# Attention peaks by a plain maximum instead of a fused mask-add and maximum, operands held once

## The edit

In the slots VectorE no longer adds the mask to the peak scores: a peak chunk is one quarter of the keys (401) for both heads of the pair, and a plain maximum over it writes two values, one for each head. If the mask isn't zero, TensorE adds it to the peak chunk with two more fp32 products, in the masked branch alone. The 40 chunks ahead of the branch keep the fused form. Each query and key operand is now held once, head 0 in rows 0 on and head 1 in rows 64 on, where it was held for each head in both places; the copies that made the second place go. Two loads of the scan of the mask are issued earlier, the loads of the third pair's operands go ahead of those of the next batch, GpSimd's fills of two operands move to VectorE, and a few waits are added for the mask's loads. The ORDER strings stay.

```diff
-MCH = 2 * LT * GROUPS * 2
+QUARTERS = 4
+MCH = LT * GROUPS * QUARTERS
...
+def first_chunk_of(k):
+
+    return k // 16, k // 4 % 4, k // 2 % 2, k % 2
+
+
 def chunk_of(k):
 
-    return k // 16, k // 4 % 4, k // 2 % 2, k % 2
+    return k // 16, k // 4 % 4, k % 4
...
-        q_op = [[sb(f"q_op{p}_{u}", [P, QC], BF16) for u in range(2)] for p in range(PAIRS)]
-        k_op = [[sb(f"k_op{p}_{u}", [P, S], BF16) for u in range(2)] for p in range(PAIRS)]
+        q_op = [sb(f"q_op{p}", [P, QC], BF16) for p in range(PAIRS)]
+        k_op = [sb(f"k_op{p}", [P, S], BF16) for p in range(PAIRS)]
...
-        peaks = sb("peaks", [P, 2, 2 * LT * GROUPS, 2])
+        peaks = sb("peaks", [P, 2, 2, GROUPS, LT, QUARTERS])
...
-                for tile in (0, TILE):
-                    eng.dma_start(k_op[0][u][tile + row:tile + row + n * HD, :], k_part[64 + u * HD:64 + (u + 1) * HD, 0:n, :])\
-                        .then_inc(slot_loaded[0], 16)
+                eng.dma_start(k_op[0][TILE * u + row:TILE * u + row + n * HD, :], k_part[64 + u * HD:64 + (u + 1) * HD, 0:n, :])\
+                    .then_inc(slot_loaded[0], 16)
...
             def load_maskT(b, part):
+
+                if b > 0:
+                    sp.wait_ge(maskT_loaded[part], (1 + part) * 16 * b)
...
-                            sp.dma_start(q_op[p][u][row:row + n * HD, half * HALF:(half + 1) * HALF],
+                            sp.dma_start(q_op[p][TILE * u + row:TILE * u + row + n * HD, half * HALF:(half + 1) * HALF],
                                          q_part[a:a + HD, qpart:qpart + 1, :].to_broadcast([HD, n, HALF]))\
                               .then_inc(slot_loaded[p], 16)
...
-                        sp.dma_start(k_op[p][u][row:row + n * HD, :], k_part[src:src + HD, 0:n, :])\
+                        sp.dma_start(k_op[p][TILE * u + row:TILE * u + row + n * HD, :], k_part[src:src + HD, 0:n, :])\
                           .then_inc(slot_loaded[p], 16)
-
-                sp.wait_ge(slot_loaded[p], loads(p, b) + FIRST_LOADS)
-                go(sp)
-                for u in range(2):
-                    for op in (q_op[p][u], k_op[p][u]):
-                        sp.dma_start(op[TILE:TILE + TERMS, :], op[0:TERMS, :]).then_inc(slot_loaded[p], 16)
...
             load_first()
-            for p in range(1, 2):
+            for p in range(1, PAIRS - 1):
 
                 sp.wait_ge(pads_ready[p], 1)
                 load_slot(0, p)
             load_x(1)
             load_maskT(0, 0)
             load_maskT(0, 1)
-            for p in range(2, PAIRS - 1):
-                sp.wait_ge(pads_ready[p], 1)
-                load_slot(0, p)
...
-            def peak_chunk(b, p, k, mod, use):
-                lt, g, u, half = chunk_of(k)
+            def peak_product(out, p, u, lt, g, c, start=True):
+                col, s0 = (g * LT + lt) * P, c * MB
+                return nc.tensor.matmul(out, lhsT=q_op[p][TILE * u:TILE * u + PAD, col:col + P],
+                                        rhs=k_op[p][TILE * u:TILE * u + PAD, s0:s0 + MB + 1], start=start, stop=True)
+
+            def first_chunk(p, k, mod, use):
+
+                lt, g, u, half = first_chunk_of(k)
                 if k == 0:
-                    pe.wait_ge(slot_loaded[p], loads(p, b + 1))
+                    pe.wait_ge(slot_loaded[p], LOADS)
                 pm_free(use)
                 for h in range(2):
-                    s0 = (2 * half + h) * MB
-                    col = (g * LT + lt) * P
-                    last = nc.tensor.matmul(PM[mod][:, h, 0:MB + 1], lhsT=q_op[p][u][TILE * h:TILE * h + PAD, col:col + P],
-                                            rhs=k_op[p][u][TILE * h:TILE * h + PAD, s0:s0 + MB + 1], start=True, stop=True)
+                    last = peak_product(PM[mod][:, h, 0:MB + 1], p, u, lt, g, 2 * half + h)
+                last.then_inc(pm_ready, 1)
+
+            def peak_chunk(b, p, k, mod, use, with_mask):
+
+                lt, g, c = chunk_of(k)
+                if k == 0:
+                    pe.wait_ge(slot_loaded[p], LOADS * (b + 1))
+                if with_mask and (k % (MCH // LT) == 0 or use == MCH + FIRST_LEAD):
+
+                    pe.wait_ge(mask_loaded[lt], 16 * (b + 1))
+                pm_free(use)
+                if with_mask:
+                    for u in range(2):
+                        nc.tensor.matmul(PM[mod][:, u, 0:MB + 1], lhsT=ident_f[:], rhs=mask_sb[:, lt, c * MB:c * MB + MB + 1],
+                                         start=True, stop=False)
+                for u in range(2):
+                    last = peak_product(PM[mod][:, u, 0:MB + 1], p, u, lt, g, c, start=not with_mask)
                 last.then_inc(pm_ready, 1)
...
-                nc.tensor.matmul(bank[0:n, :], lhsT=k_op[p][u][TILE * u:TILE * u + ROWS, st * P:st * P + n],
-                                 rhs=q_op[p][u][TILE * u:TILE * u + ROWS, half * HALF:(half + 1) * HALF],
+                nc.tensor.matmul(bank[0:n, :], lhsT=k_op[p][TILE * u:TILE * u + ROWS, st * P:st * P + n],
+                                 rhs=q_op[p][TILE * u:TILE * u + ROWS, half * HALF:(half + 1) * HALF],
...
+                    if k % 2:
+                        scan_load(k // 2)
                 else:
                     take_v(0, k, PX[n % 3], n)
 
             load_first_k(act, 1)
-
-            act.wait_ge(q_first, FIRST_Q)
-            go(act)
-            for u in range(2):
-                act.dma_start(q_op[0][u][TILE:TILE + TERMS, :], q_op[0][u][0:TERMS, :]).then_inc(slot_loaded[0], 16)
-            for n in range(SCAN_RING):
+            for n in range(2, SCAN_RING):
                 scan_load(n)
             for n in range(SCANS):
...
         def _(dve):
-            def peak_chunk(b, p, k, mod, use):
-                lt, g, u, half = chunk_of(k)
-                pair = PAIRS * b + p
-                if k == 0 and pair >= 2:
-
-                    dve.wait_ge(max_done, pair - 1)
-                if k % (MCH // 2) == 0:
-                    dve.wait_ge(mask_loaded[lt], 16 * (b + 1))
+            def first_chunk(p, k, mod, use):
+
+                lt, g, u, half = first_chunk_of(k)
+                if p == 0 and k % (MCH // LT) == 0:
+                    dve.wait_ge(mask_loaded[lt], 16)
                 dve.wait_ge(pm_ready, use + 1)
                 go(dve)
                 m = mask_sb[:, lt, 2 * half * MB:2 * half * MB + 2 * MB]
                 twice = bass.AP(m.tensor, m.offset, [list(m.ap[0]), [MB, 2], [1, MB + 1]])
                 nc.vector.tensor_tensor_reduce(out=masked[:, mod], in0=PM[mod][:, :, 0:MB + 1], in1=twice, scale=1.0,
                                                scalar=LOWEST, op0=ALU.add, op1=ALU.max,
-                                               accum_out=peaks[:, p % 2, (u * GROUPS + g) * LT + lt, half:half + 1])\
+                                               accum_out=peaks[:, p, u, g, lt, 2 * half:2 * half + 1]).then_inc(pm_taken, 1)
+                if k == MCH - 1:
+                    reduce_pair(p, use)
+
+            def reduce_pair(pair, use):
+
+                dve.wait_ge(pm_taken, use + 1)
+                nc.vector.tensor_reduce(neg_max[:, pair % 2, :], peaks[:, pair % 2].rearrange("p u g t c -> p (u g t) c"),
+                                        axis=AX.X, op=ALU.max, negate=True).then_inc(max_done, 1)
+
+            def peak_chunk(pair, k, mod, use):
+                lt, g, c = chunk_of(k)
+                if k == 0:
+
+                    dve.wait_ge(max_done, pair - 1)
+                dve.wait_ge(pm_ready, use + 1)
+                nc.vector.tensor_reduce(peaks[:, pair % 2, :, g, lt, c], PM[mod][:, :, 0:MB + 1], axis=AX.X, op=ALU.max)\
                     .then_inc(pm_taken, 1)
                 if k == MCH - 1:
                     if pair >= 2:
 
                         dve.wait_ge(max_split, 4 * (pair - 1))
-
-                    dve.wait_ge(pm_taken, use + 1)
-                    nc.vector.tensor_reduce(neg_max[:, p % 2, :], peaks[:, p % 2], axis=AX.X, op=ALU.max,
-                                            negate=True).then_inc(max_done, 1)
+                    reduce_pair(pair, use)
...
+            def pads(p):
+                nc.vector.memset(k_op[p][:], 1.0).then_inc(pads_ready[p], 1)
+
             for p in range(2):
-                for u in range(2):
-                    last = nc.vector.memset(k_op[p][u][:], 1.0)
-                last.then_inc(pads_ready[p], 1)
+                pads(p)
+            nc.vector.memset(peaks[:], LOWEST).then_inc(peaks_ready, 1)
+            dve.wait_ge(peaks_ready, 1)
             split_q(dve, nc.vector, 0, PROJECTION.index(("Q", 1)))
             for h, c in enumerate((1, 3)):
                 split_k(dve, nc.vector, 0, h, PROJECTION.index(("KV", c)))
+            for p in range(2, PAIRS):
+                pads(p)
             for k in range(MCH):
-                peak_chunk(0, 0, k, k % 2, k)
+                first_chunk(0, k, k % 2, k)
             for k in range(FIRST_LEAD):
...
```

(28 more changed lines are left out.)

## The program it belongs to

```python
q = (hidden_state @ Wq + bq).reshape(b, l, 8, 4, 8).transpose(0, 2, 3, 1, 4)
k = (encoder_hidden_state @ Wk + bk).reshape(b, s, 8, 8).transpose(0, 2, 1, 3)
v = (encoder_hidden_state @ Wv + bv).reshape(b, s, 8, 8).transpose(0, 2, 1, 3)
scores = jnp.einsum('bkgld,bksd->bkgls', q, k) * (1.0 / jnp.sqrt(8))
scores = scores + encoder_attention_mask[:, :, None, :, :]
attn = jax.nn.softmax(scores, axis=-1)
out = jnp.einsum('bkgls,bksd->bkgld', attn, v)
out = out.transpose(0, 3, 1, 2, 4).reshape(b, l, 256) @ Wo + bo
x = out + hidden_state
mu, var = jnp.mean(x, axis=-1, keepdims=True), jnp.var(x, axis=-1, keepdims=True)
return (x - mu) * jax.lax.rsqrt(var + 1e-6) * gamma + beta
```

## Baseline

| | before |
|---|---|
| median of 3 runs | 1176.71 us |
| profiled execution: time / span | 1177.03 / 1175.2 us |
| TensorE busy | 1089.6 us (93%) |
| VectorE busy | 1010.1 us (86%) |
| ScalarE busy | 983.6 us (84%) |
| GpSimd busy | 263.6 us (22%) |
| mean granted TensorE clock | 0.959 |
| DMA, total | 94.43 MB, mean 80 GB/s |

### One profiled run, no edit

One profiled execution on the slowest core, in us unless ns is written; L12 is line 12 of the kernel. 1 busy time (PEld: TensorE's weight loads), 2 busy tenths in 40 slices (PEclk: granted clock), 3 DMA queues, 4 the chain that ended last, 5 costly groups with the idle time before them and its releaser, 6 DMA issues.

```text
span 1175.2 us, 29548 instructions
## 1 busy us (share of the span) xinstructions
PE 1089.6 (93%) x10984; PEld 376.2 (32%) x10984; DVE 1010.1 (86%) x2199; ACT 983.6 (84%) x1850; POOL 263.6 (22%) x445
## 2 busy tenths in 40 slices
PE   4447999999999999999999999999999999998995
PEld 2012333333333333333333333333333333332332
DVE  6767799988999999998999899999999899999911
ACT  1466789988998889988999789988999789988894
POOL 4000241035101341024211351015210351012000
PEclk8558899999999999999999999999999999999997
DMA  5992024220342124220342215320242214220000
GB/s 173 323 303 52 18 66 137 67 57 21 86 128 66 50 66 138 67 62 17 74 137 64 58 37 163 71 60 18 66 138 68 63 24 113 68 60 21 3 2 11
DMA packets 58387, 94.43 MB, mean 80 GB/s; under 512 B 10681, under 2 KB 44481, under 8 KB 58241
## 3 DMA queue, kind: packets, MB, share of 16 engines
q1 hardware_dynamic: 51312, 70.86, 24.0%
q10 hardware_dynamic: 3728, 14.67, 3.7%
q0 software_dynamic: 3200, 6.98, 1.8%
HBM read 57.71 MB, written 2.10 MB: 51 GB/s over the span
## 4 chain that ended last, share of the span: by engine, by line
PE 74%; DVE 11%; issue 8%; DMA 5%; ACT 1%; ACTq 1%; POOL 0%; DVEq 0%; POOLq 0%
PE PO L587 32%; PE PM L550 17%; PE PX L579 16%; DVE masked L862 8%; DMA probs<-in_mask_flat 4%; PE PX L527 4%; PE PX L610 1%; PE PX L631 1%; PE PX L516 1%; DVE peaks L862 1%; DMA bkv_sb<-in_bkv 1%; ACT probs L793 1%; PE PX L538 1%; ACT probs L757 1%; PE PM L561 0%
## 5 line engine op out<-in xcount | busy, mean ns | idle before, releaser
L862 DVE CUSTOM_DVE_ANT_1 masked<-PM,mask_sb 128x802 bf16<-128x802 f32 x1024 | 964.0, 989 | 90.0 <-PE PM L550 77.8
L793 ACT ACTIVATE probs<-PX 128x512 f32<-128x512 f32 (+1 forms) x1664 | 886.3, 595 | 73.0 <-PE PX L579 63.9
L587 PE MATMUL PO<-probs,v_op 128*32 128x256 f32 x6656 | 518.0, 391 | 0.5 <-ACT o_sb L763 0.5
L550 PE MATMUL PM<-k_op,q_op 48*128 48x401 bf16 x2048 | 364.2, 346 | 47.4 <-DVE peaks L862 25.9
L579 PE MATMUL PX<-q_op,k_op 51*128 51x512 bf16 (+1 forms) x1664 | 344.5, 386 | 10.1 <-POOL flag L986 9.1
L587 PEld LDWEIGHTS PO<-probs,v_op 128*32 128x32 f32 x6656 | 139.0, 108 | 215.4 <-issue 149.4
L550 PEld LDWEIGHTS PM<-k_op,q_op 48*128 48x128 bf16 x2048 | 101.1, 94 | 303.9 <-DVE peaks L862 184.9
L579 PEld LDWEIGHTS PX<-q_op,k_op 51*128 51x128 bf16 (+1 forms) x1664 | 112.9, 95 | 187.4 <-ACT probs L793 155.0
L977 POOL TENSOR_TENSOR att<-oq_sb,recip 128x128 f32<-128x128 f32 x32 | 12.9, 404 | 446.1 <-DVE recip L898 446.1
L862 DVE DVE_READ_ACCUMULATOR2_ANT peaks<- 128x1 f32 x1024 | 84.8, 83 | 0.0
L947 POOL CAST max_part<-neg_max 128x16 bf16<-128x16 f32 x32 | 6.3, 196 | 271.0 <-DVE neg_max L872 271.0
(11 more groups left out here) (70 smaller groups left out, 343.4 us busy)
## 6 DMA issues: line engine op xcount, KB each, us to landing
probs<-in_mask_flat ACTq DMA_DIRECT2D x16, 800.5 KB, 12.3
ctxT_sb<-in_ctxT SPq DMA_DIRECT2D x24, 400.0 KB, 8.0
k_op<-k_op SPq DMA_DIRECT2D x62, 150.1 KB
maskT_sb<-in_maskT SPq DMA_DIRECT2D x8, 896.0 KB, 6.3
mask_sb<-in_maskN POOLq DMA_DIRECT2D x8, 800.5 KB, 7.4
mask_sb<-in_maskN SPq DMA_DIRECT2D x8, 800.5 KB, 4.8
q_op<-q_op SPq DMA_DIRECT2D x62, 96.0 KB
maskT_sb<-in_maskT SPq DMA_DIRECT2D x8, 640.0 KB
```

The lines of the kernel that those rows point to most:

```text
L550: last = nc.tensor.matmul(PM[mod][:, h, 0:MB + 1], lhsT=q_op[p][u][TILE * h:TILE * h + PAD, col:col + P], rhs=k_op[p][u][TILE * h:TILE * h ...
L587: last = nc.tensor.matmul(PO[32 * j:32 * j + VW, a:a + L], lhsT=v_op[p][0:n, st, j % 2, :], rhs=probs[0:n, ring, j, a:a + L], start=st == ...
L793: nc.scalar.activation(probs[0:n, (ST * p + st) % PRING, half * 2 + u, :], PX[use % 3][0:n, :], ACT.Exp).then_inc(px_taken, 1)
L862: nc.vector.tensor_tensor_reduce(out=masked[:, mod], in0=PM[mod][:, :, 0:MB + 1], in1=twice, scale=1.0, scalar=LOWEST, op0=ALU.add, op1=AL ...
```

## On the chip

Faster: a run takes 2.8% less time than it did.

The changed kernel takes 1144.4 us (median of 4 runs, 1143.52 to 1145.16), beside 1177.05 us before: a ratio of 0.972, 95% interval 0.9699 to 0.9741. It is 32.7 us faster. The forecast was 1165 us with a range from 1143 to 1176: the direction was right and the range held the time, but the gain was forecast at 12 us and was nearly three times as large.

A forecast was written before the change was run, and what follows sets the result against it. It took TensorE, VectorE and ScalarE as nearly tied in the steady part and the mask scan's loads as the start's chain. 1176.7 - 5 (steady chunks) - 7 (start) = 1164.7 us; predicted 1165 us, range 1143 to 1176.

The forecast's parts named there:

- 5 us in the slots: Steady peak chunks: 10 ns saved on each of some 980, half of it kept, gives 5 us.
- The plain maximum is hardly shorter than the fused operation: VectorE's steady peak chunks: new reduce 150 + 835 = 985 ns, against 989 ns for the fused add-and-maximum.
- Ten nanoseconds saved on each chunk: VectorE, some 980 steady chunks: dropping the 83 ns accumulator read, mostly overlapped already, and the extra wait instruction saves 10 ns each.
- Only half would be kept: Steady part: TensorE's waits for VectorE and ScalarE nearly equal (38.0, 38.9 us of 280), so ScalarE takes back half.
- TensorE's work is unchanged: Peak products without a mask: still two 401-column products per chunk on the two row tiles, as before.
- The start gains 7 us: Mask scan, 30 to 80 us: earlier loads and no copies could free 8 us; VectorE's first chunks leave 7.
- The way to the other side: Steady chunks: plain reduces don't overlap, 985 ns instead of 940, costing 22 us less the start's 7: 1192 us; slower 0.12.

## Review

### Why the prediction had the direction right and the gain too small

The change made the kernel 32.7 us faster (1177.05 to 1144.4 us, ratio 0.972), where 12 us were forecast: 5 us in the slots and 7 us at the start. The slots gained most: 16.4 us over 28 of the 32 (938.0 to 921.6 us). The main cause there is the handover of a peak chunk from TensorE to VectorE, lengthened by a no-operation that stood between VectorE's wait and its operation and that the change left out. Putting it back into the changed kernel cost 8.3 us (1152.69 us), 6.9 of them in those 28 slots; taking it alone out of the kernel before gained 11.3 us (1178.15 to 1166.87 us).

- **The plain maximum is hardly shorter than the fused operation: right.** It was put at 985 ns; it took 987, and the fused one 989. Whoever expects a gain from the plain operation because it does less finds almost none in its duration.
- **Ten nanoseconds saved on each chunk, for the accumulator read and the no-operation together: this step failed.** For a chunk that follows another at once it is right: start to start fell from 0.915 to 0.904 us. But the no-operation's price isn't in that, nor in busy time: it comes due when VectorE waits for TensorE. A waiting chunk began 0.49 us behind the start of its products with it and 0.39 us without, ten times the figure of the forecast. With two PM buffers each such delay returns as a later release: TensorE's wait for VectorE was 38.0 us of 280 before, 25.9 after, and 34.6 with the no-operation put back alone. The forecast had 5 us kept in the slots; 16.4 us over 28 x 32 = 896 chunks is 18 ns on each.
- **Only half would be kept, since ScalarE is nearly tied: the share was about right, the reason not.** TensorE's wait for VectorE fell by 12.1 us of 280, and the slots got shorter by 4.9 us of 280, some 40%. But the wait for ScalarE rose by 1.1 us only (38.9 to 40.0); more went into waits without a releaser in the profile (23.8 to 28.6 us ahead of the peak products).
- **TensorE's work is unchanged, two products per chunk on two row tiles: right in the slots, wrong ahead of them.** In the 40 first chunks both products lie in one row tile and cover 0.85 us instead of 0.52, at a granted clock of 0.50. It cost nothing, since TensorE then waited 6.9 us for GpSimd to tell whether the mask is zero.
- **What is left of the slots' gain** depends on the side from which it is counted. With the no-operation put back the 28 slots took 928.5 us, 9.5 less than the 938.0 before; without it on both sides a batch took 131.7 us with the whole change and 132.1 to 132.3 without, 3 to 5 us over 28 slots. That the two differ fits the no-operation itself costing less ahead of the plain maximum: 0.06 us at a waiting chunk (0.45 to 0.39) against 0.10 ahead of the fused operation. Why it does is open. The copies' traffic isn't the rest, since with the copies put back the slots took 922.0 instead of 921.6 us. The 11 ns from chunk to chunk fit it: on the some 540 chunks that follow at once they are an estimated 6 us of VectorE's time, part of it kept. No run isolates them from the other grouping of the products and the mask's waits.
- **The start gains 7 us: the size was right, the reason half right.** The first exponential came 7.2 us earlier (84.2 to 77.0 us). The scan did get shorter, by 12.1 us (its last step on ScalarE ended at 82.0 us before and 69.9 after), but only 7.2 of them could be used: now GpSimd binds the start, by a 7.86 us gap ahead of its sum across partitions. So the two scan loads issued earlier, which brought the scan forward by 5.2 us (75.1 to 69.9), gave nothing in the time: with them late again the kernel took 1144.33 us. The copies weigh little on the scan: put back, they moved its end by 2.3 us (69.9 to 72.2), and the first exponential came at 90.7 us there because they held up the first pair's products. The remaining 4.6 us of the scan belong to what else changed in the order of the loads and their waits; which part, no run tells.
- **GpSimd's wait behind the sum across partitions: missed altogether.** The first addition after it stood still for 7.46 us, in the chain of the first slot. The change added one addition whose result nobody reads, issued where GpSimd had nothing to do, and it took that wait over; without it the kernel took 1152.13 us, 7.7 us more. The kernel before had shown it: at 110 us its chain has 7.39 us of "issue" between two small operations on GpSimd. The Trainium skill, "GPSIMD Engine Reference", in "Instruction dispatch", says that the first call of freshly loaded GpSimd code costs about 6 us with nothing in the profile. The gaps here look like that, but are longer (7.46, 7.45 and 7.86 us; 6.73 us at the addition in the run without the small one), and they come also when it goes back from the sum across partitions to an ordinary addition; that it is code loading, no row of this case shows.
- **The way to the other side, reduces that don't overlap (1192 us), didn't happen**: 984 of them cover 918.9 us, 0.934 us each, though one lasts 987 ns.

The sum of what was measured: 8.3 us for the no-operation, 9.5 us for the rest of the slots, 7.2 us for the start and 7.7 us for GpSimd's wait, 32.7 us. Two of these are medians of whole runs and two are counted in single traces, and the first holds some 2.4 us of the first slot, which GpSimd's wait shortened too (42.9 to 33.3 us in all), so that an agreement this close is partly luck. The forecast's start of 7 us against 7.2 measured is luck in part as well: a scan 12.1 us shorter met a bound that the forecast didn't have.

### What to carry to other kernels

Price what stands between a semaphore's wait and the operation behind it by the waits it ends, not by busy time: with two buffers between two engines that are nearly tied, a tenth of a microsecond at the handover of those chunks that wait was worth 11.3 us, while 11 ns from chunk to chunk fit a gain of 3 to 5 us. Look through the chain of the start of the kernel for "issue" gaps of several microseconds on GpSimd, and put an operation of the kind that follows in a place where its first call costs nothing. Before operands are held once instead of twice, ask which products ran side by side only because of the second copy: the number of outputs of VectorE's operation decided it here, and with both products of a chunk in one row tile and the same operation on VectorE the 28 slots took 1045.2 us instead of 938.0.

### What the runs showed of the hardware that was not expected

A no-operation of VectorE between a wait and an operation delayed a waiting chunk by 0.10 us ahead of the fused add and maximum (0.49 to 0.39 us) and by 0.06 us ahead of the plain maximum (0.45 to 0.39 us); it cost a kernel of 1024 fused chunks 11.3 us and one of 984 plain ones 8.3 us. VectorE's chunks without a wait between them overlap: one of 0.99 us follows another after 0.90 us (plain) or 0.91 us (fused, with its accumulator read). Behind a sum across partitions GpSimd's next addition began 7.5 us late (6.73 us in one run), though a cast between them did not, and a sum across partitions began 7.86 us behind the transfers issued before it. Two 401-column products of 48 rows cover 0.34 us together on two row tiles and 0.51 us on one, and at half the granted clock 0.52 and 0.85 us. And 16 MB more traffic in the queues, from copies that nothing reads, changed the 28 slots by 0.4 us (921.6 to 922.0).
